# Self-attention: weight loading and splitting moved from a stage of its own into the attention stage

### Which function is being tuned?

```python
def proj(W):
    y = (x @ W.T).reshape(B, T, H, dk).transpose(0, 2, 1, 3)
    return y.reshape(B, H, S, SEG, dk).transpose(2, 0, 1, 3, 4)
Qs, Ks, Vs = (proj(W_q), proj(W_k), proj(W_v))
...
x = _layernorm(x + _L0_attn_ref(x, L0_attn_W_q, ..., L0_attn_beta_param), axis=-1)
x = _layernorm(x + _L0_xattn_ref(x, ctx_1024, ...), axis=-1)
x = _layernorm(x + _L0_ffn_ref(x, L0_ffn_w_gate, L0_ffn_w_up, L0_ffn_w_down), axis=-1)
```

### What was edited?

The stage for the weights is gone. The attention stage issues Wq, x, Wk, beta, Wv and Wo itself and splits them between its other work; the two raw slots are `p_t` and `feat`, tiles of the attention that have the size of one weight. TensorE waits for the split of Wq, Wk and Wv before the first item that uses each.

```diff
-        split_weights_stage(nc, [(src, hi, lo) for ...], "aw", lambda sp: fetch_x(sp, 0))
...
+        raw = [tile.rearrange("p (k d) -> p k d", k=K) for tile in
+               (p_t[:, :, :, :].rearrange("p g h c -> p (g h c)"), feat[:, :, :, :, :].rearrange("p r f j c -> p (r f j c)"))]
+        JOBS = [(src, hi, lo) for src, (hi, lo) in zip(w, (wq, wk, wv, wo))]
+        WQ, WK, WV, WO = 1, 2, 3, 4
...
         @block.sync
+            def load_w(n):
+                if n >= 2:
+                    sp.wait_ge(w_lo_done, n - 1)
+                sp.dma_start(raw[n % 2], JOBS[n][0]).then_inc(w_loaded[n % 2], 16)
+
+            load_w(0)
+            fetch_x(sp, 0)
+            load_w(1)
             sp.dma_start(beta_b[:, :], beta).then_inc(s["beta_loaded"], 16)
+            load_w(2)
+            load_w(3)
...
         @block.tensor
             for i in range(NI):
                 if i >= 2:
                     pe.wait_ge(s["proj_out"], i - 1)
+                if i < 2 or i == 8:
+                    pe.wait_ge(w_lo_done, (WQ, WK)[i] if i < 2 else WV)
                 project(0, 0, i, i % 2)
+            pe.wait_ge(w_lo_done, WO)
...
         @block.scalar
-            act.wait_ge(s["beta_loaded"], 16)
-            nc.scalar.activation(ones_v[:, :], beta_b[:, :], ACT.Exp).then_inc(s["beta_exp"], 1)
-            nc.scalar.activation(beta_b[:, :], beta_b[:, :], ACT.Exp, scale=-1.0).then_inc(s["beta_exp"], 1)
+            def w_high(n):
+                act.wait_ge(w_loaded[n % 2], 16 * (n // 2 + 1))
+                nc.scalar.activation(JOBS[n][1][:, :, :], raw[n % 2], ACT.Copy).then_inc(w_hi_done, 1)
...
+            w_high(0)
             for k in range(K):
                 x_high(0, 0, k)
-            act.wait_ge(s["pool_consts"], CONSTS_POOL)
+            w_high(1)
+            act.wait_ge(s["beta_loaded"], 16)
+            nc.scalar.activation(ones_v[:, :], beta_b[:, :], ACT.Exp).then_inc(s["beta_exp"], 1)
+            nc.scalar.activation(beta_b[:, :], beta_b[:, :], ACT.Exp, scale=-1.0).then_inc(s["beta_exp"], 1)
             for i in range(NI):
                 item_out(0, 0, i, i % 2)
+                if i == 1:
+                    w_high(2)
+                if i == 3:
+                    w_high(3)
                 if i == 8:
                     feat_exp(0, 0, 0, 0)
+            act.wait_ge(s["pool_consts"], CONSTS_POOL)
...
         @block.gpsimd
-            for tile in (p_t, top):
-                nc.gpsimd.memset(tile[:], 0.0).then_inc(s["pool_consts"], 1)
+            nc.gpsimd.memset(top[:, :, :], 0.0).then_inc(s["pool_consts"], 1)
...
+            pool.wait_ge(w_lo_done, WV)
+            nc.gpsimd.memset(p_t[:, :, :, :], 0.0).then_inc(s["pool_consts"], 1)
...
         @block.vector
+            def w_low(n):
+                dve.wait_ge(w_hi_done, n + 1)
+                nc.vector.tensor_tensor(JOBS[n][2][:, :, :], raw[n % 2], JOBS[n][1][:, :, :], ALU.subtract).then_inc(w_lo_done, 1)
+
+            w_low(0)
             for k in range(K):
                 x_low(0, 0, k)
-            dve.wait_ge(s["pool_consts"], CONSTS_POOL)
+            w_low(1)
+            dve.wait_ge(s["pool_consts"], CONSTS_POOL - 1)
             dve.wait_ge(s["beta_exp"], 2)
...
             dve.wait_ge(s["consts_done"], CONSTS_DVE)
+            w_low(2)
+            w_low(3)
+            dve.wait_ge(w_lo_done, WO)
```

More of the change, by code:

```diff
@@ L50, in batches @@
     emit(NB - 1, 1, False, True)
[L53 to L84, removed]
 def self_phase(nc, ident, identb, x, x_t, x1, w, beta, NB):
@@ L114, in fetch_x @@
             sp.dma_start(x_in[:, :, :], x_t[bass.ds(c, 1), :, :, :].rearrange("b k p t -> p (b k) t")).then_inc(x_loaded, 16)
-        split_weights_stage(nc, [(src, hi, lo) for src, (hi, lo) in zip(w, (wq, wk, wv, wo))], "aw", lambda sp: fetch_x(sp, 0))
         xt = [(sb(f"xt_hi{u}", [P, K, TB], F32R), sb(f"xt_lo{u}", [P, K, TB], F32R)) for u in range(2)]
@@ L151, in self_phase @@
         stored = [sem(f"stored{u}") for u in range(2)]
+        w_loaded = [sem(f"w_loaded{u}") for u in range(2)]
+        w_hi_done, w_lo_done = sem("w_hi_done"), sem("w_lo_done")
         N = 4 * NB
```

### Where does the old version spend its time?

How to read it: one execution, slowest core, us unless ns; L and a number is a source line. 1 busy time by engine, 2 the same in 40 slices (tenths; PEclk the granted TensorE clock), 3 DMA queues, 4 the chain that set the end, 5 groups by cost and what they waited for, 6 DMA issues and landing times. The chain is left out here.

```text
span 3998.8 us, 88030 instructions
## 1 busy us (share of the span) xinstructions
PE 3616.1 (90%) x37584; PEld 2925.2 (73%) x37584; DVE 2635.5 (66%) x4569; ACT 1596.4 (40%) x1845; POOL 762.4 (19%) x598
## 2 busy tenths in 40 slices
PE   6999999999999699999986999999999940399999
PEld 5777777777777577777765888887888830288887
DVE  3777777776777537877776555555666657666666
ACT  3333333333332223333322333336888865433332
POOL 1333333332333101111110000002112200022222
PEclk9999999999999799999998999999999975699999
DMA  2111111111111302222213433336888789755552
GB/s 80 40 40 50 39 40 40 48 41 35 40 39 34 111 22 89 75 86 75 86 56 116 150 135 149 131 127 263 307 306 307 294 323 417 305 213 208 207 206 77
DMA packets 157336, 540.40 MB, mean 135 GB/s; under 512 B 22944, under 2 KB 22944, under 8 KB 128544
## 3 DMA queue, kind: packets, MB, share of 16 engines
q1 hardware_dynamic: 156960, 534.88, 36.3%
HBM read 325.11 MB, written 209.72 MB: 134 GB/s over the span
## 5 line engine op out<-in xcount | busy, mean ns | idle before, releaser
L1973 PE MATMUL dn_acc<-ffn_wd_hi,dn_o_hi 128*128 128x512 f32 x768 | 299.9, 390 | 54.5 <-DVE dn_o_lo L2002 54.5
L522 POOL TENSOR_SCALAR_AFFINE_SELECT a_p_t<-a_p_t 128x1024 f32<-128x1024 f32 x128 | 204.2, 1617 | 553.8 <-ACT a_p_t L448 553.8
L1368 PE MATMUL ga_acc<-ffn_xt_hi,ffn_wg_hi 128*128 128x512 f32 x768 | 308.4, 402 | 0.6 <-DVE ffn_wg_lo L1451 0.6
L1600 PE MATMUL up_acc<-ffn_xt_hi,ffn_wu_hi 128*128 128x512 f32 x768 | 300.1, 391 | 6.5 <-PEq L1265 6.5
L1368 PE MATMUL ga_acc<-ffn_xt_hi,ffn_wg_lo 128*128 128x512 f32 x768 | 302.3, 394 | 0.0
L1368 PE MATMUL ga_acc<-ffn_xt_lo,ffn_wg_hi 128*128 128x512 f32 x768 | 301.3, 392 | 0.0
L1600 PE MATMUL up_acc<-ffn_xt_lo,ffn_wu_hi 128*128 128x512 f32 x768 | 299.9, 391 | 0.0
L1600 PE MATMUL up_acc<-ffn_xt_hi,ffn_wu_lo 128*128 128x512 f32 x768 | 299.7, 390 | 0.0
L1973 PE MATMUL dn_acc<-ffn_wd_lo,dn_o_hi 128*128 128x512 f32 x768 | 299.7, 390 | 0.0
L1973 PE MATMUL dn_acc<-ffn_wd_hi,dn_o_lo 128*128 128x512 f32 x768 | 299.7, 390 | 0.0
L1473 DVE TENSOR_REDUCE ffn_gate_max<-ga_stage 128x1 f32<-128x512 f32 x192 | 131.5, 685 | 232.2 <-ACT ga_stage L1407 232.2
(11 more groups left out here) (265 smaller groups left out, 9349.3 us busy)
## 6 DMA issues: line engine op xcount, KB each, us to landing
gate<-ga_stage SPq DMA_DIRECT2D x48, 1024.0 KB, 3.9
up_g_in<-gate SPq DMA_DIRECT2D x48, 1024.0 KB, 8.0
up<-up_stage SPq DMA_DIRECT2D x48, 1024.0 KB, 3.9
ffn_u_in<-up SPq DMA_DIRECT2D x48, 1024.0 KB, 19.2
ffn_u_in<-up SPq DMA_DIRECT2D x14, 3072.0 KB, 10.5
silu<-up_h_int SPq DMA_DIRECT2D x48, 512.0 KB, 4.8
silu_abs<-up_h_abs SPq DMA_DIRECT2D x48, 512.0 KB, 6.2
pt_h_abs<-silu_abs SPq DMA_DIRECT2D x48, 512.0 KB, 19.8
```

What stands on the lines that cost most here:

```text
L522: nc.gpsimd.affine_select(out=keys, in_=keys, compare_op=ALU.is_ge, fill=0.0, base=(1 - g) * S, pattern=[[0, HG * K], [1, S]], channel_mul ...
L1368: mm = nc.tensor.matmul(acc[:, n % 4, :], w[:, k, j * P:(j + 1) * P], x[:, k, :], start=(k == 0 and m == 0), stop=(k == K - 1 and m == 2))
L1600: mm = nc.tensor.matmul(acc[:, n % 8, :], w[:, k, j * P:(j + 1) * P], x[:, k, :], start=(k == 0 and m == 0), stop=(k == K - 1 and m == 2))
L1973: mm = nc.tensor.matmul(acc[:, n % 4, :], o[:, n % 2, j, :], w[:, j, :], start=(j == 0 and m == 0), stop=(j == J - 1 and m == 2))
```

### What were the times without the change?

| | |
|---|---|
| Time, median of 3 runs | 3995.94 us (3995.45 to 4003.06) |
| Profiled execution: its time, its span | 4000.47 us, 3998.8 us |
| PE (TensorE) busy | 3616.1 us, 90% of the span |
| PEld (weight loads) busy | 2925.2 us, 73% |
| DVE (VectorE) busy | 2635.5 us, 66% |
| ACT (ScalarE) busy | 1596.4 us, 40% |
| POOL (GpSimd) busy | 762.4 us, 19% |
| Mean granted TensorE clock | 0.953 |

### What was expected?

The prediction took TensorE's 31.8 us wait for its first matmul, behind serial preparation ending with x, as the head's bound. Starting at 15.7 gains 16.1 us: 3995.9 - 16 = 3980 us, range 3973 to 3989.

### What happened to the run time?

The kernel needs nearly the same time, 0.38% less.

The changed kernel takes 3985.76 us in the median of 22 runs (3974.79 to 3996.54), the kernel before 4000.8 us in 22 runs beside them (3992.13 to 4016.0). The ratio is 0.9962, 95% interval 0.9954 to 0.9971: about 15.2 us faster, by the interval 11.6 to 18.4 us. The measured time lies in the predicted range, from 3973 to 3989, and 5.8 us above its centre of 3980.

A forecast was written before the change was run, and what follows sets the result against it.

The forecast's parts named there:

- the 16 us: Head of self-attention: the first matmul starts at about 15.7 instead of 31.8 us, a gain of 16.1 us.
- the separate block: Head: all four weights are loaded and split before the stage's own block opens, and only then is x split.
- The chain of the head: Head: Wq's subtraction ends at 13.2, x lands at about 11.6, its subtraction takes 2.50, first matmul at about 15.7 us.
- The later weights are hidden: First projections: Wk ends near 18.0 us; copies of Wv and Wo fit, 2.5 us of work in 2.7 us.
- the microsecond set aside for it: ScalarE's copies of Wv and Wo between evacuations: at most a microsecond might be lost there.
- The shift reaches the end: After the head: TensorE is busy 622.2 of 633.0 us and phases run one after another, so the gain arrives undiminished.
- The clock as the way to the other side: Last 1700 us: granted clock falling from 0.93 to 0.92 loses about 18 us, near 3998; slower by over 0.2%: 0.03.

The follow-up runs named there:

- the repeat: The changed kernel run again, unchanged, on the same chip as the two experimental kernels: 3989.08 us median of 12 runs, ratio 0.9953 to the kernel before.

### Why was the prediction right?

**The main cause.** TensorE's first matmul started at 15.7 instead of 31.8 us, and the rest of the program ran as before: ratio 0.9962 (0.9954 to 0.9971), 15 us of 4000. Some 13 of the 16 us come from taking the splits of Wk, Wv and Wo off the way to the first projection: when all four weights were split first again, in the changed kernel and with all else kept, the first matmul went back to 28.40 us and the time to 3997.76, against 3989.08 us for the changed kernel on the same chip (by the ratios to the kernel before, 0.9983 and 0.9953, 12 us). The other 3 us come from beta: with only its wait moved behind the copies of x, the kernel before began its first matmul at 28.45 us. The prediction had the 16 us right as a difference of two starts, but it named only the weights and the separate block as what stood in the way. Beta's wait was in its sum without being seen, and the block by itself costs 0.3 us.

**The chain of the head.** The prediction laid out Wq's landing (8.94), its copy and subtraction (end at 13.2), x in second place in the queue (11.6) and x's subtraction (2.50) to a first matmul at 15.7 us. The trace has 8.95, 13.18, 11.74, 2.49 and 15.73. This worked because only the order changed: each operation kept the duration that it had in the trace of before.

**The later weights are hidden.** Predicted: Wk ready near 18.0, ScalarE's copies of Wv and Wo between the evacuations in which it empties the PSUM banks of finished projections, with little to spare. Wk was ready at 18.6: it is third in the queue now, ScalarE could start its copy only at 14.38, and its subtraction waited 0.73 us for the copy, a wait that the forecast put at nothing. It was still 1.7 us before use at 20.28. The margin behind the copies of Wv and Wo was 0.32 us, against 2.72 - 2.51 = 0.2 us by the forecast; the microsecond set aside for it was not needed.

**The shift reaches the end.** Predicted, because TensorE is busy for 622 of 633 us behind the head: the loop had no idle time in which an earlier start could drown. From the second to the twelfth clearing of `a_state`, which GpSimd does once in a batch, the kernel before took 800.3 us and the changed one 800.4 (801.0 in the repeat), and the twelfth came 17.1 us earlier in one pair of traces and 16.2 us in the repeat. That these lie within a microsecond of 16.1 owes something to luck: the changed kernel lost 0.2 us (in the repeat 0.7) in its slow first matmuls and won 1.5 us in one stretch of 46 matmuls that the kernel before ran at a granted clock of 0.65 and the changed one at 1.00. The prediction had neither term. Behind the loop the shift is shown by the times of the runs alone.

**The clock as the way to the other side.** Named as the strongest way to a slower end was a granted clock that falls from 0.93 to 0.92 in the last 1700 us. It did not come: it was 0.93 in both traces. But the spread of the runs goes with the clock: among the 22 of the changed kernel those at a mean granted clock of 0.951 took 3995.4 to 3996.5 us, those at 0.957 took 3974.8 to 3977.0. It was a term of the width, not of the centre. The absolute centre was 5.8 us too low (3980 against 3985.76), most of it because the three runs of before that it started from had a median of 3995.94 and the 22 have 4000.8; the difference of 16 against a measured 15 is well inside the interval.

### What carries over to other kernels?

Look at what ends the first wait of the bounding engine, and ask of each piece ahead of it whether the first instruction needs it; what it doesn't need is moved behind, if the engines that do it have room between their steady jobs (here 2.5 us of work in 2.7 us). A small transfer deserves the same question as a large one: here ScalarE stood still until 8 KB had landed, 2.7 us after their issue, with the copies of x behind that wait. Such a gain is a fixed number of microseconds: it survives where the bounding engine has no idle time further on, and it shows in one early event in two traces, ahead of the first stretch in which the granted clock differs, long before the total can show it.

### What did the runs show of the hardware?

**One program, two clocks.** The first execution and the repeat of the changed kernel run the same instructions. Between GpSimd's last clearing of `a_state` and the first load of cross-attention one needed 78.7 us and the other 84.0 us. First the one, then the repeat (start:end, length, busy us of PE, PEld, DVE, ACT and POOL with counts, granted clock, DMA share, GB/s):

```profile
1255.20:1333.90 78.70, 55.99 (x1455) 42.50 (x1452) 56.66 (x123) 16.57 (x24) 24.41 (x23) 0.85 0.11 36
```

```profile
1258.50:1342.50 84.00, 61.37 (x1455) 46.74 (x1452) 53.87 (x123) 16.57 (x24) 24.27 (x23) 0.77 0.10 34
```

The same 1455 matmuls, 5.4 us more of TensorE's time, at a granted clock of 0.77 instead of 0.85: this drain of the loop, where TensorE waits often, has part of its time at the lower level (1.2 GHz), and how much of it differs from one execution to the next. A shift against the kernel before that is read behind such a stretch (19.6 us in the first pair of traces, 11.0 us with the repeat) is not the gain.

**Slow first matmuls that the column does not show.** In all five traces the first matmuls of 128x512 start 0.43 us apart and the later ones 0.23 us. The kernel before has the same 0.43 us between 73 and 75 us, at a granted clock of 0.50, but over its first matmuls (31.8 to 34.5 us) the column reads 1.00. How long the slow start lasts differs: TensorE turned to Wk 4.31 us after its first matmul in the kernel before, 4.55 and 5.00 us in the two executions of the changed one, 5.28 us in the changed kernel with all weights split first, and 5.29 us in the kernel before with only the wait for beta moved.

**VectorE became 27 us busier, for nothing.** One group, the features of k, took 30.0 us more; the others together took 3.3 us less. Its rows in the page's groups (xcount | busy us, mean ns | idle before), first before, then the changed kernel:

```profile
L593 DVE SCALAR_TENSOR_TENSOR a_feat<-a_k_t,a_f_exp 128x512 f32<-128x512 f32 x64 | 63.6, 994 | 0.0
```

```profile
L594 DVE SCALAR_TENSOR_TENSOR a_feat<-a_k_t,a_f_exp 128x512 f32<-128x512 f32 x64 | 93.6, 1462 | 0.0
```

It doesn't take the moved weights: with the wait for beta alone moved in the kernel before, the group took 99.1 us. Each of these operations takes 0.69 or 1.62 us, and in both traces every slow one starts beside GpSimd's mask of `a_p_t`. The same place in the two timelines, first before, then the changed kernel:

```profile
415.69 0.68 DVE L593 SCALAR_TENSOR_TENSOR a_feat<-a_q_t,a_f_exp 128x512 f32<-128x512 f32 x1
415.73 3.35 POOL L522 TENSOR_SCALAR_AFFINE_SELECT a_p_t<-a_p_t 128x1024 f32<-128x1024 f32 x2 [8.06 <-ACT a_p_t L448]
416.29 0.68 DVE L593 SCALAR_TENSOR_TENSOR a_feat<-a_k_t,a_f_exp 128x512 f32<-128x512 f32 x1
```

```profile
398.44 0.69 DVE L594 SCALAR_TENSOR_TENSOR a_feat<-a_q_t,a_f_exp 128x512 f32<-128x512 f32 x1
398.47 3.20 POOL L514 TENSOR_SCALAR_AFFINE_SELECT a_p_t<-a_p_t 128x1024 f32<-128x1024 f32 x2 [8.06 <-ACT a_p_t L430]
399.04 1.63 DVE L594 SCALAR_TENSOR_TENSOR a_feat<-a_k_t,a_f_exp 128x512 f32<-128x512 f32 x1
```

The same operation at the same distance from the mask's start takes 0.68 us in one trace and 1.63 us in the other. So running beside the mask is not enough: in the kernel before 61 of the 64 start beside it too, and 40 of these are fast. Where the operation is fast the mask is the longer one, 3.35 against 3.20 us here. The Trainium skill, "GPSIMD Engine Reference", section "Specifications", says that GpSimd shares its SBUF interfaces with VectorE and that they contend when VectorE reads two SBUF inputs. This operation reads two, and the rows agree in that one of the two engines is slowed. What decides which of them it is stays open; no run here isolates it. It cost nothing: from the second to the twelfth clearing of `a_state` there are 800.3 us before and 800.4 us in the changed kernel.

**The latency of a small transfer.** The 8 KB of beta took 2.7 us from issue to landing in the kernel before (25.69 to 28.39), and with its wait moved away the first matmul came 2.9 us sooner after the last split. The Trainium skill, "DMA: Bandwidth & Descriptors", section "Anatomy of one DMA", puts the fixed part of a transfer on GpSimd's path at about 2.0 us whatever its size. This transfer was issued by SyncE and not by GpSimd; its 2.7 us is of that order and above it.
